# A two-layer transformer block on one core: the first expert layer moved between attention batches 5 and 6, experts' outputs sent by index, residual and norm inside the step loop

## The chip, the cores and the metric

The kernel runs on one core of a Trainium2 chip. A core has a matrix engine (TensorE, PE in the rows), a vector engine (DVE), a scalar engine (ACT), GpSimd (POOL), an engine that here only starts DMAs (SyncE, SP), and 16 DMA engines that move data between its on-chip memory and HBM. The engines run their own instruction streams and meet at semaphores. The metric is the device time of one execution in microseconds, as a median of three runs.

## The reference, cut to what matters

Sixteen sequences of 256 tokens with 128 features go through two layers, in float32. Both layers have the same frame:

```python
xn = _layernorm(x)
s = attention(xn)
g = _silu(experts(xn))
x = x + s * g
```

In layer 0, attention has 16 heads of 64 with normalised q and k, two null keys per head, an ALiBi bias and a causal mask (and a norm of its own ahead of it); the experts are 8, each token goes to the one with the largest logit, through `gelu(x @ W1[e] + b1[e]) @ W2[e] + b2[e]` with 512 hidden features. In layer 1, attention has one head of 128 with a causal mask, then a norm of `out + v` and a matrix `Wfc`; each token goes to two of 8 experts, with gates, and a capacity per expert. What matters for the order of the work: in a layer, attention and experts both depend on `xn` alone, and they meet only in the residual.

## The kernel before, in words

Tokens lie in 32 tiles of 128 (`NT`), two tiles to a sequence; a sequence is called a batch here. Each engine has its own hand-written program (`sync`, `gpsimd`, `tensor`, `scalar`, `vector`), so the order of the instructions on an engine is the order in the code. Long-lived buffers are `XN` (the normalised tokens, later the experts' outputs), `RA` (the doubly normalised, turned tokens; later x), and `RS_` (x at first, then attention's output); the rest is cut from one arena.

*Start.* SP loads x in two halves and the weights. DVE computes the statistics of x (`norm_stats`, L263), ACT normalises (`normalise_tiles`, L277), DVE takes statistics of the result, ACT normalises again, TensorE turns both results, ACT puts the turned ones into `XNT` and `RA`, and a DMA takes each batch's part of `RA` into `xa`. From the first result come the routing logits, masks, ranks and rows of the first expert layer, on TensorE and DVE.

*Layer-0 attention.* A step is one batch. It runs over 8 head pairs c. For a pair, TensorE makes scores (L840), DVE adds the bias and takes row maxima (`rows_max`, L1301), ACT takes the exponential (L1106), TensorE turns it (L855), DVE moves it out (L1310), TensorE weighs the values (L867). In the same step the ring, a pair of PSUM banks, serves twelve projection units (L824) of the batch after next and eight turns of q and k (L830) of the next. For those, POOL squares the raw q and k (L701), DVE sums the squares (L1223) and makes a first guess of the inverse root (`seeds`, L1230), POOL refines it by twelve small multiplications (`newton`, L711) and scales q and k (L716); it also scales the outputs of the batch before (`scale_out`, L731). SP sends the softmax denominators through HBM to spread them over partitions (`spread`) and loads the next `xa`. The steps 2 to 13 are six passes of a loop over two steps on TensorE.

*First expert layer.* `scatter_rows` (L405) sends a tile of `XN` by an indirect DMA on POOL to the rows of `expert_rows` that its tokens' experts own, six tiles behind each of the steps 10 to 13 and eight after. Between steps 14 and 15 `ffn_tensor`, `ffn_scalar`, `ffn_vector` and `ffn_sync` go over 23 blocks of 256 rows, each with one expert's weights, and SP stores a block's result to `expert_out`. After it, POOL gathers 32 tiles from there (L413).

*Between the layers.* After step 15: projection of the last batch, silu on ACT, product on POOL (L762), sum on DVE (L1401), norm, logits, masks, ranks, rows; then POOL scatters 64 tiles while TensorE runs layer 1's attention, one batch after the other.

*Second expert layer and end.* 39 blocks; then POOL gathers 64 tiles, while the norm of attention's output and `Wfc` are done; DVE mixes the two experts' rows with their gates (L1477, L1480), ACT takes silu, DVE multiplies (L1487) and adds to x (L1488), SP stores.

## Time and profile before

| quantity | value |
|---|---|
| median of three runs | 1234.08 us (1233.99 to 1237.33) |
| profiled execution, its own time | 1240.02 us |
| span of its records | 1238.2 us |
| busy: TensorE matmul, DVE, ACT, POOL | 1005.3, 682.7, 661.6, 612.2 us |
| start, until step 0 runs | 0 to 92.8 us |
| steps 0 to 14 | 92.8 to 697.2 us |
| first expert layer | 697.2 to 787.9 us |
| step 15 | 787.9 to 814.4 us |
| residual, norm, routing, layer-1 attention, scatter | 814.4 to 990.4 us |
| second expert layer | 990.4 to 1141.1 us |
| end | 1141.1 to 1238.2 us |

Times in the rows are microseconds from the span's start. A row of a timeline gives start, duration, engine, line of the kernel, operation, what it writes and reads, and how many instructions it stands for; in brackets stands how long the engine idled before it and what ended that. A boundary of a stage is the start of the first matmul that belongs to it, or the end of the last.

### The profile page before, as it was taken

How to read it: one execution, taken by the hardware profiler on the slowest of the kernel's cores; microseconds unless marked ns; L12 is line 12 of the kernel's file. 1: busy time of each engine (PE TensorE's matmuls, PEld its weight loads, DVE VectorE, ACT ScalarE, POOL GpSimd, SP SyncE). 2: the span in 40 equal slices, each digit the busy share in tenths (PEclk: the TensorE clock that was granted, in tenths of full speed). 3: DMA queues.
4: the chain of work that ended last, by engine and by line, in shares of the span. 5: the costliest groups of instructions: out<-in, count | busy, mean ns of one | idle time of the engine just before them, and what ended most of it. 6: DMA issues, size and time to landing. Idle time of an engine off the chain costs nothing.

```text
span 1238.2 us, 23519 instructions
## 1 busy us (share of the span) xinstructions
PE 1005.3 (81%) x6705; PEld 741.7 (60%) x6705; DVE 682.7 (55%) x2576; ACT 661.6 (53%) x1935; POOL 612.2 (49%) x720
## 2 busy tenths in 40 slices
PE   0698999999999999999999899923759299998300
PEld 0455566666666566666666699723748189998300
DVE  6748777667667676667677411526466112222653
ACT  4546766766677667665767545531324045544510
POOL 0365755665657565776787300374057710000775
PEclk9999999999999999999999999975579699999665
DMA  7300110111011101120112677260012357775122
GB/s 267 131 1 5 40 33 13 36 40 38 5 35 39 39 5 34 40 52 18 39 48 48 172 227 228 82 154 9 9 62 98 122 152 225 232 230 153 52 81 72
DMA packets 94860, 104.15 MB, mean 84 GB/s; under 512 B 9888, under 2 KB 81216, under 8 KB 94528
## 3 DMA queue, kind: packets, MB, share of 16 engines
q1 hardware_dynamic: 88640, 90.75, 26.0%
q0 software_dynamic: 6144, 12.60, 3.3%
q8 instruction: 22, 0.36, 0.1%
q14 instruction: 54, 0.44, 0.1%
HBM read 77.23 MB, written 21.89 MB: 80 GB/s over the span
## 4 chain that ended last, share of the span: by engine, by line
PE 57%; POOL 16%; issue 10%; DVE 8%; ACT 5%; DMA 2%; POOLq 0%; SPq 0%; DVEq 0%; ACTq 0%
PE bank L824 11%; PE bank L494 9%; PE bank L483 8%; PE bank L840 7%; POOL expert_rows L405 6%; PE bank L867 5%; POOL arena L413 5%; PE bank L855 4%; PE bank L830 4%; PE bank L892 4%; POOL XN L413 2%; ACT arena L1106 2%; DVE arena L1301 2%; POOL arena L711 1%; POOL arena L716 1%
## 5 line engine op out<-in xcount | busy, mean ns | idle before, releaser
L1106 ACT ACTIVATE arena<-arena 128x128 f32<-128x128 f32 (+1 forms) x512 | 226.8, 446 | 109.2 <-DVE arena L1301 109.0
L1301 DVE CUSTOM_DVE_ANT_0 arena<-bank,arena 128x128 f32<-128x128 f32 (+1 forms) x512 | 183.1, 413 | 144.5 <-PE bank L840 129.7
L701 POOL TENSOR_TENSOR arena<-arena 128x512 f32<-128x512 f32 x128 | 132.3, 1042 | 197.0 <-ACT arena L1090 185.7
L824 PE MATMUL bank<-arena 128*128 128x512 f32 x384 | 207.9, 631 | 6.2 <-ACT arena L1095 3.1
L413 POOL DMA_INDIRECT arena<-expert_out,slots x64 | 66.1, 1032 | 169.4 <-DMA expert_out<-arena 150.2
L1310 DVE COPY arena<-bank 128x384 f32<-128x384 f32 x256 | 130.2, 550 | 28.5 <-PE bank L855 28.0
L523 ACT ACTIVATE arena<-bank,arena 128x256 f32<-128x256 f32 x248 | 97.1, 476 | 85.3 <-PE bank L483 85.1
L405 POOL DMA_INDIRECT expert_rows<-XN,slots x96 | 93.8, 977 | 76.2 <-DVE slots L380 48.0
L1090 ACT ACTIVATE arena<-bank 128x512 f32<-128x512 f32 x192 | 113.0, 588 | 34.5 <-PE bank L824 34.4
L716 POOL TENSOR_TENSOR arena<-arena 128x512 f32<-128x512 f32 x128 | 130.3, 1053 | 1.3
L840 PE MATMUL bank<-arena 64*128 64x128 f32 (+1 forms) x1024 | 119.8, 353 | 9.8 <-DVE arena L1301 9.3
L543 DVE TENSOR_TENSOR arena<-bank,arena 128x256 f32<-128x256 f32 x62 | 26.3, 425 | 183.7 <-PE bank L494 180.8
L855 PEld LDWEIGHTS bank<-const,arena 128*128 128x128 f32 x768 | 91.1, 141 | 55.1 <-issue 55.0
L494 PEld LDWEIGHTS bank<-arena 128*128 128x128 f32 x992 | 120.2, 192 | 6.1 <-ACT arena L523 3.0
L494 PE MATMUL bank<-arena 128*128 128x128 f32 x992 | 120.9, 275 | 2.1 <-ACT arena L523 2.1
L483 PE MATMUL bank<-arena 128*128 128x256 f32 x496 | 119.1, 384 | 0.2 <-DVE arena L535 0.2
L867 PE MATMUL bank<-arena 128*64 128x256 f32 (+1 forms) x1024 | 112.6, 341 | 1.7 <-DVE arena L1310 1.2
L840 PEld LDWEIGHTS bank<-arena 64*128 64x128 f32 x1024 | 67.7, 188 | 64.8 <-issue 40.6
L855 PE MATMUL bank<-const,arena 128*128 128x128 f32 x768 | 105.7, 274 | 0.0
L867 PEld LDWEIGHTS bank<-arena 128*64 128x64 f32 x1024 | 62.6, 137 | 63.4 <-issue 40.8
L1106 ACT ACTIVATION_READ_ACCUMULATOR arena<-arena 128x1 f32 x512 | 97.4, 190 | 0.0
L483 PEld LDWEIGHTS bank<-arena 128*128 128x128 f32 x496 | 90.5, 192 | 10.8 <-DVE arena L535 0.8
(217 smaller groups left out, 1541.2 us busy)
## 6 DMA issues: line engine op xcount, KB each, us to landing
arena<-in_wp SPq DMA_DIRECT2D x62, 514.0 KB, 3.2
arena<-recip_rows SPq DMA_DIRECT2D x32, 512.0 KB, 6.6
arena<-expert_rows SPq DMA_DIRECT2D x62, 128.0 KB, 2.8
expert_out<-arena SPq DMA_DIRECT2D x62, 128.0 KB, 3.2
expert_rows<-arena SPq DMA_DIRECT2D x1, 4992.0 KB, 26.1
arena<-in_b SPq DMA_DIRECT2D x62, 64.0 KB, 3.5
arena<-in_alibi SPq DMA_DIRECT2D x1, 2048.0 KB, 10.1
arena<-RA SPq DMA_DIRECT2D x16, 128.0 KB, 2.1
```

The source lines that it names most:

```text
L405: pool.indirect_dma_start(xe[:, :], bass.IndirectOffsetOnAxis(ap=slots[:, k, i:i + 1], axis=0), XN[:, i, :], None, bounds_check=NBLK1 * BL ...
L413: pool.indirect_dma_start((GA[:, k, i, :] if layer else XN[:, i, :]), None, ye[0:rows, :], bass.IndirectOffsetOnAxis(ap=slots[:, k, i:i + ...
L483: mm = pe.matmul(HB[2 * (q % 2) + c // 2][:, (c % 2) * BLK:(c % 2 + 1) * BLK], wb[:, q, c * P:(c + 1) * P], xbT[:, q % 2, :], start=True, ...
L494: mm = pe.matmul(YB[p][:, t * D:(t + 1) * D], hT[:, p, c * BLK + t * P:c * BLK + (t + 1) * P], wb[:, q, DFF + c * D:DFF + (c + 1) * D], st ...
L701: pool.tensor_tensor(sq[:, i % 2], r, r, ALU.mult).then_inc(S["sq_done"], 1)
L716: pool.tensor_tensor(raw[:, t, 512 * k:512 * k + 512].rearrange("p (h d) -> p h d", d=DH), raw[:, t, 512 * k:512 * k + 512].rearrange("p ( ...
L824: mm = pe.matmul(RING[bnk][:, :], xa[:, p, t * P:(t + 1) * P], wqkv[:, 512 * k:512 * k + 512], start=True, stop=True)
L840: mm = pe.matmul(SBANK[k][:, P * t:P * t + n], qT[r:r + 64, p, c, t * P:(t + 1) * P], kT[r:r + 64, p, c, 0:n], start=True, stop=True)
L855: mm = pe.transpose(TBANK[k][:, P * j:P * j + P], SPb[:, c % 2, 384 * k + P * j:384 * k + P * j + P], ident)
L867: mm = pe.matmul(OB[64 * k:64 * k + 64, N * (c % 2) + P * j:N * (c % 2) + N], Vt[:, p, j, DH * h:DH * h + DH], PTb[:, c % 2, 384 * k + N * ...
L1106: ins = act.activation(w, w, ACT.Exp, bias=nm[:, p, 16 * t + h:16 * t + h + 1], scale=-1.0, accum_out=den[:, p, 16 * t + h:16 * t + h + 1])
L1301: ins = v.tensor_tensor_reduce(out=SPb[:, c % 2, 384 * k + P * t:384 * k + P * t + n], in0=SBANK[k][:, P * t:P * t + n], in1=alibi[:, h, N ...
```

## The change

*The start.* x comes in parts of 4, 12 and 16 tiles, the weights of q, k and v early. The second norm's mean and root are worked out from the first one's statistics (`norm_twice`), so that both results are made from x, the second one on DVE. The turned tokens of batches 0 and 1 go from PSUM straight into `xa`. All twelve projection units of batch 0 stand ahead of the logits, the ranks behind all first units.

```diff
-RING_FIRST = [("unit", u, 0) for u in range(8)] + [("qk", s, 0) for s in range(8)] + \
-             [("unit", u, 1) for u in range(8)] + [("unit", u, 0) for u in range(8, 12)]
+RING_FIRST = [("unit", u, 0) for u in range(NU)] + [("qk", s, 0) for s in range(8)] + \
+             [("unit", u, 1) for u in range(8)]
```

```diff
+            v.tensor_scalar(VE2[:, 0, s], MV[:, s, 1], EPS, None, ALU.add)
+            link(v.tensor_scalar(VE2[:, 1, s], MV[:, s, 1], 1.0 + EPS, EPS * EPS, ALU.mult, ALU.add))
+            rsqrt(v, link, RSTD2[:, :, s], VE2[:, :, s], T3[:, :, s], T4[:, :, s])
+            v.scalar_tensor_tensor(out=NMR2[:, :, s], in0=MV[:, s, 0].unsqueeze(1).to_broadcast([P, 2, n]), scalar=-1.0,
```

*The first expert layer's place.* The scatter stands behind steps 1 to 4, eight tiles each; the expert layer stands between steps 5 and 6 (`FB = 5`) and uses `XN`, `RS_` and `RA` for its weights, hidden values and results. `ffn_sync` orders the first weights after the scatter has landed.

```diff
             sp.wait_ge(S["owner_ready"], layer + 1)
-            for j in range(NBUF):
-                load_weights(j, j)
-            sp.wait_ge(S["scattered"], scattered)
-            if layer == 0:
-                sp.wait_ge(S["y_evac"], 2 * (NB - 2))
+            if layer:
+                sp.wait_ge(S["ttr_done"], NB * 16)
+                for j in range(NBUF):
+                    load_weights(j, j)
+                sp.wait_ge(S["scattered"], scattered)
+                sp.wait_ge(S["first0"], 16 * NT // 2)
+                sp.wait_ge(S["first1"], 16 * NT // 2)
+            else:
+                sp.wait_ge(S["scattered"], scattered)
+                for j in range(NBUF):
+                    load_weights(j, j)
             for j in range(NBUF):
                 load_rows(j, j)
```

*Outputs by index.* A row in the expert buffers has 129 numbers: the last is the token's id (`ROW`). A block copies its ids out, and POOL sends the block's two result tiles with indirect DMAs to the tokens' places (`ffn_send`); rows that no token owns carry an id out of bounds. For the second choices of layer 1 the id is raised by T, after the first choices of that half have landed. The gathers, and the stores by SP, are gone; at the end SP loads 16 pieces of 4 tiles.

```diff
+        def ffn_send(pool, layer, nblk, base):
+            yb, idx = FFNB[layer][5:7]
+
+            def send(j, q, i):
+                pool.wait_ge(S["ye_evac"], j + (base + 1))
+                pool.sem_inc(S["send_seen"], 1)
+                for t in range(2):
+                    pool.indirect_dma_start(
+                        yt[layer][:, :], bass.IndirectOffsetOnAxis(ap=idx[:, q, t:t + 1], axis=0), yb[:, q, t * D:(t + 1) * D], None,
+                        bounds_check=(1 + layer) * T - 1, oob_is_err=False).then_inc(S[f"sent{q}"], 16)
+
+            quads(pool, 0, nblk - 1, send)
```

The block's DVE part waits for the send of its result buffer, four blocks earlier, and copies the ids:

```diff
+            def evac_x(j, q, i):
                 v.wait_ge(S["xT_full"], j + (base + 1))
-                v.tensor_copy(xbT[:, p, :], XT[p][:, 0:BLK]).then_inc(S["xT_evac"], 1)
+                if layer or not isinstance(j, int) or j >= NBUF:
+                    v.wait_ge(S[f"sent{q}"], (i + counts[q]) * 32)
+                v.tensor_copy(idx[:, q, :], xb[:, q, :, D].bitcast(I32))
+                v.tensor_copy(xbT[:, q % 2, :], XT[q % 2][:, 0:BLK]).then_inc(S["xT_evac"], 1)
```

*Residual and norm in the loop.* In steps 6 to 15 a set of tiles gets its residual and second norm: sets 0 to 3 have 4 tiles, sets 4 to 11 two. SP loads x and the experts' outputs of the set, ACT takes exp(-g) and at the end of the step normalises, POOL multiplies (`gated`), DVE does the rest by pairs:

```diff
+            def x1_sum(m):
+
+                t, n = set_tiles(m), 2 * len(SETS[m])
+                v.wait_ge(S["neg_exp"], m + 1)
+                link(v.tensor_scalar(eg[:, m % 2, 0:n], eg[:, m % 2, 0:n], 1.0, None, ALU.add))
+                link(v.reciprocal(eg[:, m % 2, 0:n], eg[:, m % 2, 0:n]))
+                v.wait_ge(S["gated"], m + 1)
+                link(v.tensor_tensor(RS_[:, t], RS_[:, t], eg[:, m % 2, 0:n], ALU.mult))
+                link(v.tensor_tensor(xr[:, t], xr[:, t], RS_[:, t], ALU.add))
+
+            def x1_part(m, c):
+                i0, n = first_tile(m), 2 * len(SETS[m])
+                if c == 3:
+                    x1_sum(m)
+                if c == 4:
+                    row_stats(v, link, xr, i0, n)
+                if c == 5:
+                    root_begin(v, link, i0, n)
+                if c == 6:
+                    root_end(v, link, i0, n)
```

Sets 10 and 11 come after step 15, set 11 amid layer 1's attention. The fills of layer 1's buffers are cut in 12 parts and spread over steps 2 to 13. The steps 6 to 15 are written out on SP, POOL, ACT and DVE; TensorE's loops cover steps 2 to 5 and 8 to 13. Layer 1's logits go in two pieces, its masks come after attention batch 5, its ranks after batch 6; `Wfc` and the norm of attention's output come ahead of the second expert layer. At the end POOL scales the second choices (L860 of the kernel after) and multiplies s by silu (L866); DVE scales the first ones and adds.

POOL's steps, with the scatters, the gating, the sends and what follows:

```diff
+            pool.wait_ge(S["slots_ready"], 1)
+            for b in range(1, FB):
+                step(b, range(8 * (b - 1), 8 * b))
+            step(FB)
+            normalise(FB + 2)
+            ffn_send(pool, 0, NBLK0, 0)
+            for b in range(FB + 1, NB):
+                step(b, normalised=b == FB + 1)
+            gated(NB - FB - 1)
             scale_out(NB - 1, 1)
-            pool.wait_ge(S["y_evac"], 2 * NB)
-            for q in range(8):
+            gated(NB - FB)
```

The next rows are the order of instructions. POOL, a step with scatters, before: squares (L701), output scaling (L731), six scatters, then the newton rounds and the scaling of q and k of the next step.

```order
L716 TENSOR_TENSOR arena<-arena 128x512 x8
L701 TENSOR_TENSOR arena<-arena 128x512 x2
L731 TENSOR_TENSOR arena<-arena 128x512 x4
L701 TENSOR_TENSOR arena<-arena 128x512 x6
L405 DMA expert_rows<-XN,slots 9984x128 x6
L711 TENSOR_TENSOR arena<-arena 128x64 x12
L716 TENSOR_TENSOR arena<-arena 128x512 x8
```

And in the kernel after, where squares are L771, output scaling L801, the scatter L464, newton L781 and q/k scaling L786; this is step 1:

```order
L781 TENSOR_TENSOR arena<-arena 128x64 x12
L786 TENSOR_TENSOR arena<-arena 128x512 x8
L771 TENSOR_TENSOR arena<-arena 128x512 x2
L801 TENSOR_TENSOR arena<-arena 128x512 x4
L771 TENSOR_TENSOR arena<-arena 128x512 x6
L464 DMA expert_rows<-XN,slots 5888x129 x8
L781 TENSOR_TENSOR arena<-arena 128x64 x12
L786 TENSOR_TENSOR arena<-arena 128x512 x8
```

Eight scatters now stand ahead of the newton rounds, and the step is the second, not the eleventh.

DVE in pair 3 of a step, before: the moved-out probabilities (L1310), the null scores of the next batch (L1282 to L1290), and the next pair's row maxima (L1301).

```order
L1310 COPY arena<-bank 128x384 x2
L1282 TENSOR_TENSOR arena<-bank,arena 128x32 x2
L1287 SCALAR_TENSOR_TENSOR arena<-arena,const 128x64
L1290 TENSOR_REDUCE arena<-arena 128x32
L1301 ISA arena<-bank,arena 128x128
L1301 ISA arena 128x1
L1301 ISA arena<-bank,arena 128x256
```

In the kernel after, in step 6, where these are L1462, L1434 to L1442 and L1453, and the set's sum is L1497 to L1501:

```order
L1462 COPY arena<-bank 128x384 x2
L1434 TENSOR_TENSOR arena<-bank,arena 128x32 x2
L1439 SCALAR_TENSOR_TENSOR arena<-arena,const 128x64
L1442 TENSOR_REDUCE arena<-arena 128x32
L1497 TENSOR_SCALAR arena<-arena 128x512
L1498 RECIPROCAL arena<-arena 128x512
L1500 TENSOR_TENSOR RS_<-RS_,arena 128x512
L1501 TENSOR_TENSOR RA<-RA,RS_ 128x512
L1453 ISA arena<-bank,arena 128x128
L1453 ISA arena 128x1
L1453 ISA arena<-bank,arena 128x256
```

Four operations over 512 columns, one of them a reciprocal, have come between the null scores and the next row maxima. Four statistics with four aggregations, seven and nine small operations stand in the same way behind pairs 4, 5 and 6.

POOL from the scatter of layer 1 to the end of the program, before: scatters L405, a fill with zeros, and gathers L413.

```order
L762 TENSOR_TENSOR RS_<-RS_,XN 128x512 x8
L405 DMA expert_rows<-XN,slots 9984x128 x64
L765 MEMSET arena 128x8192
L413 DMA arena<-expert_out,slots 128x128 x64
L86 UNCONDITIONAL_BRANCH
```

After: scatters L464 in halves with the ids raised between (L851), sends L525, and the products of the end (L860, L866).

```order
L464 DMA expert_rows<-XN,slots 9984x129 x32
L851 ISA
L851 TENSOR_SCALAR XN<-XN 128x16
L464 DMA expert_rows<-XN,slots 9984x129 x16
L851 TENSOR_SCALAR XN<-XN 128x16
L464 DMA expert_rows<-XN,slots 9984x129 x16
L473 UNCONDITIONAL_BRANCH
L473 ISA
L525 DMA expert_out<-arena 8448x128 x2
L522 REGISTER_ALU
L525 DMA expert_out<-arena 8448x128 x2
```

The 64 gathers behind the expert layer have become two sends in each block, and products follow them.

## Rows read from the trace of the kernel before

**Rows 1.** The page, section 4: the chain that ended last, share of the span by engine.
```profile
PE 57%; POOL 16%; issue 10%; DVE 8%; ACT 5%; DMA 2%; POOLq 0%; SPq 0%; DVEq 0%; ACTq 0%
```

**Rows 2.** Windows by stage: length, busy us (count) by engine, clock, DMA share, GB/s.
```profile
0.00:92.80 92.80, 50.72 (x257) 33.44 (x258) 55.44 (x275) 46.62 (x96) 31.46 (x50) 0.98 0.39 133
92.80:697.20 604.40, 587.58 (x4059) 378.98 (x4058) 428.09 (x1579) 409.40 (x1336) 392.39 (x494) 0.99 0.16 36
697.20:787.90 90.70, 87.16 (x599) 81.11 (x598) 18.31 (x47) 43.69 (x98) 4.95 (x4) 1.00 0.68 201
...
814.40:990.40 176.00, 91.64 (x477) 79.01 (x477) 79.78 (x319) 47.63 (x130) 96.97 (x92) 0.68 0.26 77
990.40:1141.10 150.70, 148.65 (x1014) 138.81 (x1014) 30.39 (x79) 73.93 (x166) 3.30 (x1) 0.99 0.67 203
1141.10:1238.20 97.10, 14.89 (x96) 13.16 (x96) 51.58 (x199) 24.92 (x50) 66.06 (x64) 0.61 0.24 67
```

**Rows 3.** Timeline of TensorE, last matmuls of five steps: start, duration, operation, count.
```profile
380.87 0.38 PE L880 MATMUL bank<-const,arena 128*48 128x128 f32 x2
...
420.70 0.38 PE L880 MATMUL bank<-const,arena 128*48 128x128 f32 x2
...
462.17 0.38 PE L880 MATMUL bank<-const,arena 128*48 128x128 f32 x2
...
543.62 0.38 PE L880 MATMUL bank<-const,arena 128*48 128x128 f32 x2
...
584.03 0.38 PE L880 MATMUL bank<-const,arena 128*48 128x128 f32 x2
```

**Rows 4.** Timeline of TensorE, first projection and first expert block [idle before <-releaser].
```profile
43.44 10.20 PE L824 MATMUL bank<-arena 128*128 128x512 f32 x16 [2.15 <-DMA arena<-RA]
...
699.08 0.91 PE L476 MATMUL bank<-const,arena 128*128 128x128 f32 x4 [1.87 <-DMA arena<-expert_rows]
```

**Rows 5.** Groups of DVE by shape: count | busy us, mean ns | idle before, releaser.
```profile
L266 DVE BATCH_NORM_STATS2 small<-RS_ 128x6 f32<-128x128 f32 x32 | 6.4, 277 | 9.6 <-DMA RS_<-in_L_attn_x 9.6
...
L269 DVE BATCH_NORM_AGGREGATE small<-small 128x2 f32<-128x6 f32 x128 | 9.5, 151 | 0.3
...
L1324 DVE RECIPROCAL arena<-arena 128x32 f32<-128x32 f32 x16 | 5.6, 353 | 0.5
...
L1436 DVE RECIPROCAL arena<-arena 128x2 f32<-128x2 f32 x16 | 2.5, 155 | 0.0
...
L1488 DVE TENSOR_TENSOR RA<-RA,RS_ 128x512 f32<-128x512 f32 x8 | 5.5, 692 | 0.3
...
L258 DVE TENSOR_SCALAR small<-small 128x16 f32<-128x16 f32 x18 | 3.5, 196 | 0.6
```

**Rows 6.** Timeline of POOL at five places.
```profile
62.09 8.59 POOL L716 TENSOR_TENSOR arena<-arena 128x512 f32<-128x512 f32 x8
...
374.09 4.62 POOL L711 TENSOR_TENSOR arena<-arena 128x64 f32<-128x64 f32 x12 [3.72 <-DVE arena L1236]
...
573.60 1.01 POOL L405 DMA_INDIRECT expert_rows<-XN,slots  x1 [0.15 <-issue]
...
580.99 4.63 POOL L711 TENSOR_TENSOR arena<-arena 128x64 f32<-128x64 f32 x12
...
905.25 1.05 POOL L405 DMA_INDIRECT expert_rows<-XN,slots  x1 [48.02 <-DVE slots L380]
...
985.79 0.97 POOL L405 DMA_INDIRECT expert_rows<-XN,slots  x1 [0.30 <-issue]
...
1143.88 1.05 POOL L413 DMA_INDIRECT arena<-expert_out,slots  x1 [150.18 <-DMA expert_out<-arena]
```

**Rows 7.** The page, section 6: DMA issues, count, KB each, us to landing.
```profile
arena<-expert_rows SPq DMA_DIRECT2D x62, 128.0 KB, 2.8
```

**Rows 8.** Timeline of DVE, one pair's row maxima and the end.
```profile
364.47 0.35 DVE L1301 CUSTOM_DVE_ANT_0 arena<-bank,arena 128x128 f32<-128x128 f32 x1 [2.41 <-PE bank L840]
...
1230.70 0.88 DVE L1477 TENSOR_SCALAR arena<-arena,small 128x128 f32<-128x128 f32 x4 [6.92 <-DMA arena<-expert_out,slots]
```

More of the change, by code:

```diff
@@ L1375, in _ @@
             SUMS = {2: (0,), 3: (1,), 4: (2, 3), 5: (4, 5), 6: (6, 7)}
[L1376 to L1377 removed]
+            for i in range(4):
                 sums(1, i)
```

850 lines of the change are left out of this document (485 added, 365 removed).

## The prediction

> **What bounds the kernel now.** I read the chain of waits first [rows 1], then the busy times by stage [rows 2], then the places that the change touches. The chain gives TensorE 57%, but POOL 16% and the issue of instructions 10%; such shares are means over stages with different limits. The stages [rows 2] show where: in the attention steps 0 to 14 (92.8 to 697.2) TensorE is busy 587.6 of 604.4 us and DVE only 428; in the first expert layer 87 of 91; in the second 149 of 151. These three are TensorE's. Three others are not: the start (TensorE 51 of 93), the stretch between step 15 and the second expert layer (92 of 176) and the end (15 of 97). So work pulled into the steps is cheap only while DVE and POOL still deliver in time, and work taken out of the three loose stretches is worth its full length.
>
> A step of 8 head pairs lasts 39.83 us (380.87 to 420.70), and 41.47 where the loop branches back (420.70 to 462.17) [rows 3]. A step with six scatters on POOL, without a branch, lasts 40.41 (543.62 to 584.03): 0.58 more.
>
> **The change, part by part.** The terms are differences of the profiled execution, whose span is 1238.2 us.
>
> *Start.* The first projection waits until 43.44 for xa, which went through RA and a DMA [rows 4]; DVE first waits 9.6 us for half of x, and a tile's statistics cost 0.28 and 0.15 us [rows 5]. After, the first part of x is an eighth, so lands in about 4 us; statistics, root and turn for four tiles are some 8 more (an estimate from 4 x 0.43 and some thirty small operations and turns of about 0.2); the first unit starts at about 12 and POOL's q/k scaling, now 62.09 to 70.7 [rows 6], ends at about 42. But the routing work (16 tiles on ACT, logits, eight units of batch 1, ranks) now comes behind it: where 22 us lie today between 70.7 and 92.8, I put 33. That gives 75.6. Batch 1's normalising starts later against step 0, 3 back. Net -15. Bounds: TensorE's own 50.7 us of work from 12 on would end at 63 (-29, not reachable, since ranks come last); if only the x arrival gains, -6. I keep -22 to -6.
>
> *Scatter of the first layer.* It moves from steps 10 to 13 (six each) and the 8 after step 14 to steps 1 to 4, eight each. POOL idles 3.72 us before the newton rounds in a plain step; with six scatters from 573.60 to 580.99 it idles not at all [rows 6], and that step is 0.58 longer. Two more at 1.28 add 2.56, all of it late: 3.1 per step, 12.6 for four, less about 2 that leaves the old steps: +10 (5 where the branch of the loop hides some, 13 with none hidden). What is late next is TensorE's turning of q and k, which takes the scaled tiles in order; newton cannot be passed on POOL's queue.
>
> *Where the first expert layer starts.* Today SP orders its weights in step 14, and at 699.08 TensorE waits 1.87 us for the rows alone [rows 4]. In the new code SP orders weights only after step 5's last projection unit, and the rows behind eight weight DMAs. A load of 128 KB of rows takes 2.8 us to land [rows 7], one of weights is four times as large and three more go with it: I take +5 (3 to 8). Step 6 then waits for the last sends, the reload of x and the gating of set 0: +3. In the loops over steps TensorE passes a branch less often: -2, by 1.65 each (41.47 less 39.83).
>
> *Gated residual and norm in the loop.* Ten of twelve sets go through DVE during steps 6 to 15. Prices [rows 5]: RECIPROCAL costs 353 ns for 32 columns and 155 for 2, so 6.6 ns a column: 512 columns 3.5 us, 256 columns 1.8. A product and an add of 128x512, 0.69 each. Statistics 4 x (0.28 + 0.15). Sixteen small operations at 0.2. One add of a constant, no dearer than a product; 0.4 taken. A set of four tiles: 0.4 + 3.5 + 1.4 + 1.7 + 3.2 = 10.2 us, on a DVE that is busy 71% of the steps [rows 2], so has some 11.6 idle in 39.83. That idle time is in pieces: 2.41 us before the row maxima of one pair is a large one [rows 8]. The burst behind pair 3's null scores is 5.3 us against some 2.6 that are free there, so 2.7 are late; statistics 0.2; the two halves of the root 1.0 and 1.5: 5.4 a step, four steps. A set of two tiles: 7.1 in all, 2.3 late, five steps. The last step takes 4. Sum 21.6 + 11.5 + 4 = +37, taken as +36. Bounds: if a RECIPROCAL of 512 columns costs as much as a product of that size (0.69), the first burst fits and half is left, +17; if nothing at all is hidden, 4 x 10.2 + 5 x 7.1 + 4 = +80. I stay near the value from the pieces of idle time.
> The rows show 6.6 ns a column between 2 and 32 columns. The Trainium skill, "VectorE: DVE Perf Modes", section "First, the fixed hardware budget", says Reciprocal is an iterative divide with a repeat count of 8; by that, an estimate, 512 columns at 0.96 GHz take 4.3 us instead of 3.5, and this sum would be some 5 us higher. [...]
>
> *Between step 15 and the second expert layer.* Today scale_out, projection, gating and the whole residual and norm stand behind 32 gathers; the first scatter starts at 905.25, 91 us after step 15 ends, and 64 of them, 1.28 apart (80.54 / 63), last until 986.8 [rows 6]; the expert layer starts at 990.4. After, only sets 10 and 11 are left, and seven of eight logits groups can go at once. From step 15's end: by estimates from the same stretch today 12 us for the last reciprocals and scaling, 5 projection, 13 gating, residual and norm, 4 turn and logits, 19 masks and ranks, and about 20 of attention steps that stand between them in DVE's order: the first scatter at +73. The scatters stay 64 with the same spacing (second choices follow first choices that landed long before). So -17. Bounds -30 (attention steps all hidden) and -5 (DVE's order holds the ranks back).
>
> *Second expert layer.* 150.7 us for 39 blocks, 3.86 each. POOL gets two indirect DMAs a block, 2.56 by the scatters' spacing: hidden. 0.
>
> *End.* 97.1 us today: 64 gathers from 1143.88 on [rows 6], and DVE's last group waits until 1230.70 for them [rows 8], 1.36 us each. After: two sends 2.6, landing and the first loads 2.8 each by the nearest row [rows 7], a little more for loads of twice the size, so 6.5; then POOL's 16 products of 128x512 at 1.07 (8.59 / 8, the q/k scaling [rows 6]) to 1.3, about 20; the last sum and store 5: 34. So -63, between -67 and -55.
>
> Sum: -15 + 10 + 5 + 3 - 2 + 36 - 17 + 0 - 63 = -43. Span 1195; the profiled execution, 1240.02, would be 1197. The median of the runs, 1234.08, stands 5.9 under it, so the forecast is **1191 us**.
>
> **Rivals.**
> *A. The residual's work is hidden.* The burst of 5.3 us becomes 2.5 and fits the 2.41 that DVE waits for TensorE; the term is 17 instead of 36: 1172. For it: DVE has 11.6 us idle a step. Against it: the slope of 6.6 ns.
> *B. DVE becomes the bound of steps 6 to 9* and three quarters of each set are late: the term is 60 (of 80): 1215. For it: 28.2 + 10.2 is 38.4 of 39.83, with an order fixed by hand. Against it: pieces of idle time do take some.
> *C. POOL's sends govern both expert layers (slower than before).* A block's two sends must both leave before the next block's result is sent; above 1.9 us a send, POOL and not TensorE sets the pace of 62 blocks. For it: in these stages the DMA engines are busy 0.67 to 0.68 of the time against 0.16 in the steps where scatters were priced [rows 2], and the first gather of the end took 1.05 us, the last scatter 0.97 [rows 6]. To eat 43 us takes 0.7 us a block, so 2.2 us a send instead of 1.28; at 2.35 the time is 1191 + 62 x (4.7 - 3.8) = 1247. Against it: the scatter spacing is the queue's issue, the same here, and the store of 128 KB that leaves is as much traffic as comes.
> *D. The start gains nothing* because routing is only moved behind the projections: 1206.
>
> **How the numbers follow.** Forecast 0.55 (alone 1180 to 1203), A 0.15, B 0.15, C 0.05, D 0.10. The range 1165 to 1218 takes in A, B and D with the bounds of start, scatter and the stretch after step 15. About 0.3% (4 us) is what a measurement can tell from no change. Faster 0.93, same 0.02, slower 0.05: slower is C alone, same the cases where B and D meet a weak gain before the second expert layer.
>
> **What would show it.** In the profile after: TensorE's first projection near 12 instead of 43, the first steady step before 80; steps 2 to 5 near 43 us, steps 6 to 9 near 45, 10 to 14 near 42; RECIPROCAL 128x512 near 3.5 us; a gap of 5 us ahead of the first expert block; first scatter of layer 1 about 73 us after step 15; blocks of 3.75 us in both expert layers with POOL idle between sends; 34 us from the last block's sum to the end. The prediction is wrong if blocks stretch beyond 4 us, if steps 6 to 9 exceed 50, or if POOL's products at the end take far over 1.3 each.

## The result, and the profile after

The changed kernel is slower by 1.7%: the median of nine runs is 1255.87 us (1251.71 to 1264.07), against 1235.60 for the kernel before in ten runs. The ratio is 1.0171, with a 95% interval of 1.0149 to 1.0193. The prediction was 1191 us, with a range of 1165 to 1218 and a chance of 0.05 for slower. The profiled execution has a span of 1253.8 us, 15.6 more than before.

The page of the kernel after, section 4, share of the chain by engine; it answers [rows 1]:

```profile
PE 50%; DVE 19%; POOL 9%; ACT 9%; issue 8%; DMA 3%; SPq 1%; POOLq 0%; DVEq 0%; ACTq 0%
```

DVE has gone from 8% to 19%, POOL from 16% to 9%. The windows by stage tell where. Columns: length, then busy us (count) of PE, PEld, DVE, ACT, POOL, then clock, DMA share, GB/s. The first three windows are the start; then come the gap ahead of the first expert layer, that layer, step 6, steps 7 to 9, steps 10 to 13, steps 14 and 15, the stretch to the first scatter of layer 1, the stretch to the second expert layer, that layer, and the end.

```profile
0.00:30.00 30.00, 15.34 (x36) 6.29 (x36) 19.26 (x87) 13.01 (x25) 9.35 (x18) 1.00 0.99 269
30.00:60.00 30.00, 24.31 (x120) 22.21 (x121) 21.36 (x93) 20.43 (x43) 11.25 (x19) 0.62 0.54 64
60.00:87.00 27.00, 23.13 (x104) 17.07 (x104) 11.67 (x34) 7.89 (x16) 8.06 (x8) 0.75 0.02 6
...
347.75:357.75 10.00, 0.22 (x3) 0.03 (x1) 0.42 (x1) 0.00 (x0) 6.48 (x7) 0.51 0.86 254
357.75:449.24 91.49, 88.71 (x599) 82.26 (x599) 20.95 (x70) 43.62 (x98) 41.76 (x43) 0.98 0.66 186
449.24:505.10 55.86, 47.02 (x291) 29.24 (x292) 38.84 (x136) 29.71 (x94) 24.98 (x32) 0.91 0.17 43
505.10:649.50 144.40, 126.02 (x824) 78.98 (x823) 116.76 (x402) 87.86 (x282) 79.17 (x100) 0.95 0.26 52
649.50:822.80 173.30, 160.84 (x1097) 102.30 (x1096) 141.03 (x515) 112.76 (x368) 102.53 (x133) 1.00 0.27 52
822.80:888.60 65.80, 59.03 (x447) 41.61 (x446) 55.77 (x220) 40.57 (x148) 15.88 (x16) 0.92 0.22 45
888.60:967.00 78.40, 56.80 (x324) 50.37 (x324) 45.21 (x162) 19.94 (x56) 6.30 (x6) 0.82 0.07 14
967.00:1054.40 87.40, 42.85 (x251) 38.22 (x252) 46.55 (x206) 30.40 (x80) 63.24 (x66) 0.73 0.29 79
1054.40:1204.70 150.30, 148.79 (x1014) 138.59 (x1014) 35.49 (x116) 73.84 (x166) 73.02 (x75) 0.99 0.68 199
1204.70:1253.80 49.10, 0.00 (x0) 0.00 (x0) 27.67 (x25) 5.04 (x8) 27.59 (x20) 0.54 0.48 128
```

In the attention steps of the kernel before TensorE was busy 0.97 of the time [rows 2]; in steps 7 to 9 it is now 126.02 of 144.40, which is 0.87. DVE is at 0.81 there, so no engine is full: they wait for one another in turn. The second expert layer has not moved, at 150.3 us against 150.7.

Cut at the same places in both traces, the terms of the prediction's sum stand so against what was measured (spans; minus is faster):

| term | predicted | measured | miss |
|---|---|---|---|
| start, to the end of step 0 (136.99 to 133.5) | -15 | -3.5 | +11.5 |
| scatter in steps 1 to 5 (202.4 to 214.1) | +10 | +11.7 | +1.7 |
| start of the first expert layer, and the layer (88.8 to 91.5) | +5, 0 | +7.9, +2.6 | +5.5 |
| steps 6 to 15 (383.5 to 439.4): wait in step 6, branches, residual | +3 -2 +36 | +55.9 | +18.9 |
| step 15 to the second expert layer (176.4 to 165.8) | -17 | -10.6 | +6.4 |
| second expert layer | 0 | 0 | 0 |
| end (97.5 to 49.1) | -63 | -48.4 | +14.6 |
| sum | -43 | +15.6 | +58.6 |

Taken apart by steps, the 55.9 are 14.4 in step 6 (8.4 were forecast: 5.4 for its set and 3 for the wait), 23.2 in steps 7 to 9 (16.2), 9.7 in steps 10 to 13 (9.2) and 8.5 in steps 14 and 15 (6.3); the 2 us that fewer branches should have saved do not show.

**Why the residual costs 56 and not 37.** Steps 7 to 9 show most of it. The timeline of DVE in step 7 of the kernel after, around pair 3: null scores, then the set's sum, then the next pair's row maxima:

```profile
522.71 0.22 DVE L1442 TENSOR_REDUCE arena<-arena 128x32 f32<-128x64 f32 x1
522.96 0.91 DVE L1497 TENSOR_SCALAR arena<-arena 128x512 f32<-128x512 f32 x1
523.91 3.35 DVE L1498 RECIPROCAL arena<-arena 128x512 f32<-128x512 f32 x1
527.29 0.69 DVE L1500 TENSOR_TENSOR RS_<-RS_,arena 128x512 f32<-128x512 f32 x1
528.02 0.69 DVE L1501 TENSOR_TENSOR RA<-RA,RS_ 128x512 f32<-128x512 f32 x1
528.92 0.35 DVE L1453 CUSTOM_DVE_ANT_0 arena<-bank,arena 128x128 f32<-128x128 f32 x1 [0.21 <-DVE RA L1501]
```

ACT and TensorE in the same stretch:

```profile
523.42 0.60 ACT L1234 ACTIVATE arena<-bank 128x512 f32<-128x512 f32 x1 [1.05 <-PE bank L968]
529.72 0.40 ACT L1224 ACTIVATE arena<-arena 128x128 f32<-128x128 f32 x1 [5.71 <-DVE arena L1453]
...
530.62 0.57 ACT L1208 ACTIVATE arena<-bank 128x512 f32<-128x512 f32 x1
```

```profile
526.42 0.60 PE L931 MATMUL bank<-const,arena 128*128 128x128 f32 x4
531.24 1.12 PE L925 MATMUL bank<-arena 128*128 128x512 f32 x2 [4.22 <-ACT arena L1208]
```

The burst itself is about as dear as it was priced: the four operations from L1497 to L1501 take 5.64 us, against 5.3. What the forecast lacked is the way that the delay takes. ACT takes the exponential (L1224) and the evacuation of a projection bank (L1208) in one fixed order. While it waits 5.71 us for the late row maxima, the bank behind them stays full, and the next projection unit on TensorE, which has nothing to do with the residual, waits 4.22. Between 531 and 537 the granted clock is then 0.72 on average, while it stands at 1.00 from 505 to 531 and from 537 to 560. Over steps 7 to 9 TensorE's 824 matmuls are busy for 126.02 us, against 119.12 for as many in steps 7 to 9 before and 121.30 in the run e_recip below, whose clock is 1.00; so some 5 to 7 of the 23.2 us are the lower clock, and the rest is waiting. The waits over steps 7 to 9 of the kernel after (us in total, times, longest):

```profile
ACT arena L1224 <- DVE arena L1453: 41.5, 15, 6.3
...
PE bank L925 <- ACT arena L1208: 12.6, 3, 4.8
```

**Why the start gained so little.** The first projection unit runs at 12.75, and the q/k scaling on POOL ends at 42.11, as expected (12 and 42). But TensorE's granted clock, 1.00 in all three windows of the start before, is 0.62 from 30 to 60 and 0.75 from 60 to 87. (Both kernels begin slowly, though the windows say 1.00 there: the first matmuls of the projection start some 0.85 us apart, before from 43.44 to 48.69, after from 12.75 to 16.30, and then 0.43 apart. What differs is the second fall.) Cut finer, the windows of the kernel after show what stands ahead of that fall:

```profile
28.00:32.00 4.00, 1.77 (x8) 1.13 (x8) 3.90 (x13) 4.00 (x12) 2.18 (x7) 0.82 1.38 145
32.00:48.00 16.00, 15.43 (x72) 14.40 (x72) 15.38 (x67) 7.20 (x13) 9.64 (x14) 0.51 0.84 99
```

TensorE was busy 1.77 us of the 4 from 28 to 32, waiting for ACT and DVE; from 32 to 48 it was busy 15.43 of 16 us and ran at 0.51, the lower of its two levels (1.2 GHz).

**Why the end is 49 and not 34.** DVE and POOL in the kernel after (timeline, two engines):

```profile
1215.88 0.69 DVE L1665 TENSOR_TENSOR arena<-arena 128x512 f32<-128x512 f32 x1 [1.00 <-POOL arena L860]
...
1218.64 1.66 DVE L1665 TENSOR_TENSOR arena<-arena 128x512 f32<-128x512 f32 x1 [1.00 <-POOL arena L860]
...
1244.47 0.69 DVE L1670 TENSOR_TENSOR RA<-RA,RS_ 128x512 f32<-128x512 f32 x1 [1.15 <-POOL RS_ L866]
```

```profile
1214.34 1.44 POOL L860 TENSOR_TENSOR arena<-arena,small 128x512 f32<-128x512 f32 x1 [5.42 <-DMA arena<-expert_out]
...
1221.17 1.71 POOL L866 TENSOR_TENSOR RS_<-RS_,arena 128x512 f32<-128x512 f32 x1
...
1242.86 1.58 POOL L866 TENSOR_TENSOR RS_<-RS_,arena 128x512 f32<-128x512 f32 x1 [2.02 <-ACT arena L1359]
```

Sends and landing took 9.6 us after the last block (priced 9.1). Then POOL's products last 30.1 us, from 1214.34 to 1244.44, where 20 were priced: they take 1.44 to 1.71 each (one takes 1.26), and most of DVE's operations beside them 1.4 to 1.75 instead of 0.69, so that each engine also waits for the other. The Trainium skill, "SBUF — State Buffer", section "SBUF: two separate sides", states a rule for this: a GpSimd operation that reads the on-chip memory (SBUF) and a DVE operation with two inputs from it share a pair of ports, and whichever starts first holds the pair for its whole instruction. The trace agrees, 0.69 with POOL idle and 1.66 beside POOL's product. SP's wait for the last store is over at 1247.65. The trace's records also hold a closing drain of GpSimd, an instruction that is not counted as busy, from 1242.83 to 1253.53. It ends 9.1 us after POOL's last product, and it ends the span, 6.1 us behind the last store.

### The profile page after: what moved, and what is told of

Same layout as the page of the kernel before. It is cut to its first block, busy times and chain, and to the rows that moved or that the text cites. A ratio compares the mean times of both kernels' runs of the same rounds, so it can differ in the third digit from the quotient of the medians.

```text
span 1253.8 us, 22578 instructions
## 1 busy us (share of the span) xinstructions
PE 1035.7 (83%) x6707; PEld 761.8 (61%) x6707; DVE 759.0 (61%) x2710; ACT 652.6 (52%) x1920; POOL 652.1 (52%) x770
## 4 chain that ended last, share of the span: by engine, by line
PE 50%; DVE 19%; POOL 9%; ACT 9%; issue 8%; DMA 3%; SPq 1%; POOLq 0%; DVEq 0%; ACTq 0%
PE bank L925 9%; PE bank L562 8%; PE bank L551 8%; POOL expert_rows L464 6%; PE bank L941 5%; ACT arena L1224 4%; PE bank L931 4%; PE bank L968 4%; DVE arena L1453 4%; PE bank L956 3%; DVE arena L1498 2%; PE bank L993 2%; PE bank L885 2%; DVE arena L1462 2%; ACT arena L1208 2%
## 5 line engine op out<-in xcount | busy, mean ns | idle before, releaser
L1224 ACT ACTIVATE arena<-arena 128x128 f32<-128x128 f32 (+1 forms) x512 | 226.8, 446 | 161.3 <-DVE arena L1453 161.2
L771 POOL TENSOR_TENSOR arena<-arena 128x512 f32<-128x512 f32 x128 | 133.2, 1049 | 227.5 <-ACT arena L1208 217.5
L1453 DVE CUSTOM_DVE_ANT_0 arena<-bank,arena 128x128 f32<-128x128 f32 (+1 forms) x512 | 183.1, 413 | 107.9 <-PE bank L941 104.2
L925 PE MATMUL bank<-arena 128*128 128x512 f32 x384 | 214.2, 647 | 35.4 <-ACT arena L1208 22.9
L1462 DVE COPY arena<-bank 128x384 f32<-128x384 f32 x256 | 130.8, 550 | 39.4 <-PE bank L956 38.3
L941 PE MATMUL bank<-arena 64*128 64x128 f32 (+1 forms) x1024 | 123.6, 361 | 8.3 <-DVE arena L1453 5.3
L786 POOL TENSOR_TENSOR arena<-arena 128x512 f32<-128x512 f32 x128 | 129.4, 1047 | 1.3
L1208 ACT ACTIVATE arena<-bank 128x512 f32<-128x512 f32 x192 | 112.6, 587 | 33.4 <-PE bank L925 33.2
L464 POOL DMA_INDIRECT expert_rows<-XN,slots x96 | 94.1, 980 | 66.4 <-DVE slots L436 37.1
L956 PEld LDWEIGHTS bank<-const,arena 128*128 128x128 f32 x768 | 93.7, 144 | 56.3 <-issue 55.0
L525 POOL DMA_INDIRECT expert_out<-arena x78 | 76.3, 978 | 81.9 <-DVE arena L612 70.0
L941 PEld LDWEIGHTS bank<-arena 64*128 64x128 f32 x1024 | 69.8, 193 | 65.4 <-issue 43.3
L956 PE MATMUL bank<-const,arena 128*128 128x128 f32 x768 | 109.1, 280 | 0.0
L925 PEld LDWEIGHTS bank<-arena 128*128 128x128 f32 x384 | 61.1, 199 | 65.4 <-ACT arena L1208 33.3
L1224 ACT ACTIVATION_READ_ACCUMULATOR arena<-arena 128x1 f32 x512 | 97.4, 190 | 0.0
L801 POOL TENSOR_TENSOR arena<-arena 128x512 f32<-128x512 f32 x64 | 79.9, 1280 | 29.8 <-DMA arena<-recip_rows 29.8
L931 PE MATMUL bank<-const,arena 128*128 128x128 f32 x512 | 83.4, 293 | 12.7 <-POOL arena L786 11.4
L1369 DVE TENSOR_REDUCE arena<-arena 128x8 f32<-128x512 f32 x128 | 83.4, 679 | 11.9 <-POOL arena L771 11.9
L781 POOL TENSOR_TENSOR arena<-arena 128x64 f32<-128x64 f32 x192 | 60.3, 314 | 57.5 <-DVE arena L1382 43.6
L592 ACT ACTIVATE arena<-bank,arena 128x256 f32<-128x256 f32 x156 | 61.0, 475 | 53.1 <-PE bank L551 53.0
```

What stands on the lines that cost most here:

```text
L464: pool.indirect_dma_start(xe[layer][:, :], bass.IndirectOffsetOnAxis(ap=slots[:, k, i:i + 1], axis=0), XN[:, i, :], None, bounds_check=(NB ...
L771: pool.tensor_tensor(sq[:, i % 2], r, r, ALU.mult).then_inc(S["sq_done"], 1)
L786: pool.tensor_tensor(raw[:, t, 512 * k:512 * k + 512].rearrange("p (h d) -> p h d", d=DH), raw[:, t, 512 * k:512 * k + 512].rearrange("p ( ...
L925: mm = pe.matmul(RING[bnk][:, :], xa[:, p, t * P:(t + 1) * P], wqkv[:, 512 * k:512 * k + 512], start=True, stop=True)
L931: mm = pe.transpose(RING[bnk][:, P * c:P * c + P], raw[:, t, 512 * k + P * c:512 * k + P * c + P], ident)
L941: mm = pe.matmul(SBANK[k][:, P * t:P * t + n], qT[r:r + 64, p, c, t * P:(t + 1) * P], kT[r:r + 64, p, c, 0:n], start=True, stop=True)
```

## The experiments

All but two (c_all and c_best) are single runs; their spans are compared with 1253.8. The code of the start is the same in most of them, and its step 0 ended between 131.4 and 134.4, so a difference of 1.5 us in one stretch means nothing. The kernel after itself took 1251.71 to 1264.07 us, so what an edit is worth is read from the stretches that it touches; of a whole time several microseconds can lie elsewhere.

**e_recip: the division made small.** It leaves out most of the silu's division (8 of 128 columns of each tile are divided).

```diff
-link(v.reciprocal(eg[:, m % 2, 0:n], eg[:, m % 2, 0:n]))
+link(v.reciprocal(eg[:, m % 2, 0:n, 0:8], eg[:, m % 2, 0:n, 0:8]))
```

> The changed kernel, with the reciprocal of a set taken over 8 of every 128 columns only; the other columns keep 1+exp(-g) undivided, so this part of the computation is left out. RECIPROCAL 128x512 cost 3.35 us in four steps and 128x256 1.75 us in eight; it should cost about 0.35 and 0.25. Theory (the burst on DVE behind pair 3 is on the path: it holds up the next row maxima, ACT waits for them, and TensorE for ACT's emptying of the ring): steps 7 to 9, now 47.9 us each, fall by 3 us of reciprocal and up to 1.5 of lowered clock to 43 to 45; steps 10 to 13, now 43.4, to about 41.8; the whole kernel -18 to -25 us. Rival (the steps are long from the sum of all that DVE got, or from ACT's and POOL's share, not from this burst): steps 7 to 9 stay at 47 or fall by under 1 us.

1232.54 us; the span falls by 23.1 to 1230.7. Window over steps 7 to 9 of this run, and TensorE at the place of the 4.22 us above:

```profile
502.00:635.20 133.20, 121.30 (x822) 76.64 (x823) 108.51 (x400) 87.81 (x282) 79.04 (x100) 1.00 0.27 56
```

```profile
525.24 1.13 PE L925 MATMUL bank<-arena 128*128 128x512 f32 x2 [0.96 <-ACT arena L1208]
```

The clock is 1.00 again. Steps 7 to 9 lose 11.0 us, for 9.0 of division taken away (3 x 3.0): what the burst delays costs more than its own length. Steps 6 to 15 lose 19.2, so 36.7 of the 55.9 remain with hardly any division left: the wait in step 6 and the other operations of the sets cost as much as the prediction gave to all of it. How the 36.7 divide among them is shown only for step 6 (e_gate).

**e_tanh: the same function without a division.** silu(g) is g/2 (1 + tanh(g/2)); two DVE operations stand in place of four.

```diff
-act.activation(eg[...], XN[:, set_tiles(m), 0:D], ACT.Exp, scale=-1.0)
+act.activation(eg[...], XN[:, set_tiles(m), 0:D], ACT.Tanh, scale=0.5)
...
-link(v.tensor_scalar(eg[...], eg[...], 1.0, None, ALU.add))
-link(v.reciprocal(eg[...], eg[...]))
-link(v.tensor_tensor(RS_[:, t], RS_[:, t], eg[...], ALU.mult))
-link(v.tensor_tensor(xr[:, t], xr[:, t], RS_[:, t], ALU.add))
+link(v.scalar_tensor_tensor(out=RS_[:, t], in0=eg[...], scalar=1.0, in1=RS_[:, t], op0=ALU.add, op1=ALU.mult))
+link(v.scalar_tensor_tensor(out=xr[:, t], in0=RS_[:, t], scalar=0.5, in1=xr[:, t], op0=ALU.mult, op1=ALU.add))
```

> The changed kernel, with silu written as g/2 (1 + tanh(g/2)): ACT takes tanh instead of the exponential, DVE does (1 + t) times the gated product and half of it plus x, two operations instead of four, with no reciprocal. DVE loses 0.91 + 3.35 us in each set of 4 tiles and 0.62 + 1.75 in each of two. Theory (the burst is on the path at one for one, and more through the clock): steps 7 to 9 from 48.1 to 42 to 44 us, steps 10 to 13 from 43.4 to 41 to 42.5, whole kernel -25 to -33 (the run without most of the reciprocal gave -23). Rival (ACT loads another table for tanh in each step, 16 times and more, and steps get longer): steps 7 to 9 over 46.

1231.66 us, span 1229.8: -24.0, just short of the expected -25 to -33. Steps 7 to 9 take 44.2, 44.7 and 43.8, as in e_recip, though add and product are gone too: the two fused operations took 1.25 and 1.41 us in the mean. Each ran beside an operation of POOL, as the slow ones at the end did; how long they take alone no run shows. ACT loaded its tables 17 times, as often as in the kernel after, and not at all in steps 7 to 9, so the rival's reloads did not come.

**e_gate: set 0 gated later.** In step 6, exp(-g) of the first set moves behind pair 2, and its gating on POOL behind the first two squares of that step.

```diff
-if c == 0 and x1 is not None:
+if c == (2 if x1 == 0 else 0) and x1 is not None:
...
-if b > FB:
+if b > FB + 1:
     gated(b - FB - 1)
...
+if b == FB + 1:
+    gated(0)
```

> The changed kernel, with ACT's exponential of set 0 behind pair 2 instead of pair 0 of step 6, and POOL's gating of set 0 behind the first two squares. Theory (step 6 costs 55.9 us from the last block's sum to its end, because ACT and POOL stand at the load of set 0, which lands 8.7 us after the last block, and DVE idles 7.5 us for them): that stretch falls to 47 to 50, the wait of 4.1 us of TensorE at 460 goes, whole kernel -6 to -9. Rival (the wait is only moved: ACT stands at pair 2 as long, since sends, order and load come one after the other): under 2 us less.

1244.49 us. The stretch from the last expert block to the end of step 6 falls from 55.9 to 51.0, just short of the expected 47 to 50. The whole falls by 11.1, more than the expected 6 to 9, but only these 4.9 lie where the edit is; some 2 lie in the unchanged start, for one. What it removes, in the kernel after (ACT and, behind it, TensorE):

```profile
457.90 0.63 ACT L1241 ACTIVATE arena<-XN 128x512 f32<-128x512 f32 x1 [3.93 <-DMA XN<-expert_out]
```

```profile
460.13 1.55 PE L925 MATMUL bank<-arena 128*128 128x512 f32 x2 [4.06 <-ACT arena L1213]
```

Again a wait on ACT's queue that is not TensorE's own stops TensorE a few instructions later.

**e_scatter: eight scatters between the squares.** They stand one by one ahead of POOL's squares, no longer as a block ahead of newton.

```diff
...
-squares(..., range(2, NQ))
-scatter_rows(pool, 0, 0, tiles, "scattered")
+squares(..., range(2, NQ), tiles[2:8])
+scatter_rows(pool, 0, 0, tiles[8:], "scattered")
```

> The changed kernel, with the eight scatters of steps 1 to 4 put one by one ahead of the eight squares of the step instead of behind them all. POOL waits 1.3 to 2.1 us before most squares for ACT's emptying of the ring, and a scatter takes 1.28. Theory (what the scatters cost is that newton stands behind eight of them in a row, 11.4 us of TensorE's waits for POOL in steps 2 to 5): TensorE's waits for q/k scaling fall to under 3 us, steps 2 to 5 to 40 to 41.5 us from 42.5 to 44.2, whole kernel -8 to -11. Rival (the scatters delay the squares themselves, so sums and seeds come later by as much): steps 2 to 5 stay within 1 us of now.

Steps 1 to 5 take 40.2, 40.2, 39.9, 40.0 and 39.2 us, against 39.9, 44.3, 42.5, 43.9 and 43.5: the place of the scatters in POOL's queue was the whole cost. Step 5 ends 15 us earlier; 11.9 arrive at the end (1243.73 us), as steps 6 to 15 were 5.8 longer in this run; why stays open.

**e_early: the first experts' weights earlier.** SP orders weights and rows at the start of step 5, each block's rows right behind its weights.

```diff
+if b == FB:
+    ffn_sync(sp, 0, NBLK0, 0, 16 * NT)
 next_xa(b, b % 2)
...
```

> The changed kernel, with SP ordering the first four blocks' weights and rows of the first expert layer at the start of step 5 (behind the landing of the scatter), ahead of the load of the next xa. Theory (the 10.2 us between step 5's last matmul and the first block are the order on SP alone, and TensorE's clock, 0.51 in that gap, costs 2 to 3 more in the first blocks): the gap falls to 2 to 3 us, the first expert layer from 91.5 to about 89, the whole kernel -9 to -11. Rival (the loads wait for the scatter's landing or run slowly beside step 5, or step 5 is held up by the later xa): gap over 7 us, or step 5 longer by as much.

TensorE at the start of the first expert layer, in the kernel after and then in this run:

```profile
357.75 1.09 PE L544 MATMUL bank<-const,arena 128*128 128x128 f32 x4 [9.78 <-DMA arena<-expert_rows]
```

```profile
347.94 1.11 PE L547 MATMUL bank<-const,arena 128*128 128x128 f32 x4 [0.51 <-DVE arena L1491]
```

The gap is gone; the layer got no shorter (92.9 us against 91.5), though the expectation had it 2 to 3 shorter: its clock is 0.53 in the first 7 us, against 0.72 in the kernel after, so the gap alone is not what lowers it. The whole falls by 8 us, to 1247.63; 9 to 11 were expected.

**e_fill: TensorE kept busy in the start.** Seventeen matmuls (the expectation says 19) into an unused bank, 34 instructions of 0.59 us in the trace, stand where TensorE waited for the logits' inputs.

```diff
+def filler(n):
+    for _ in range(n):
+        pe.matmul(OB[:, :], ident, wqkv[:, 0:512], start=True, stop=True)
...
+FILL, FILL2, FILL3 = {1: 4, 4: 5}, {1: 2}, {1: 2, 5: 4}
```

> The changed kernel, with 19 dummy matmuls (128x512, into a PSUM bank not yet in use) put on TensorE ahead of its waits in the first routing logits. In the changed kernel TensorE stood still for parts of 26.6 to 32.6 us and its granted clock fell to 0.50 from 32 to 48 and again from 60 to 71, while before it was at 1.00 there. Theory (the start gained 3.5 us and not 15 because TensorE did its work behind the q/k scaling at the lower clock): the clock stays at or near 1.00 until 87 us, step 0 ends at 122 to 127 instead of 133.5, whole kernel -7 to -11. Rival (DVE's and ACT's order holds the start; a faster TensorE only waits longer): step 0 ends within 2 us of 133.5.

1246.42 us, span 1244.6. The windows of the start in this run:

```profile
30.00:60.00 30.00, 29.29 (x180) 21.25 (x178) 21.24 (x93) 21.80 (x45) 11.21 (x18) 1.00 0.53 61
60.00:87.00 27.00, 23.03 (x104) 14.49 (x103) 16.04 (x48) 10.66 (x28) 13.17 (x22) 0.81 0.02 5
```

The clock is 1.00 between 30 and 60, and step 0 ends at 126.7, 6.8 earlier, by adding work. That is more than half of the 11.5 by which the term "Start" missed; the clock from 60 on is still 0.81, where 1.00 was expected.

**e_tail: POOL out of the end.** ACT scales the second choices, DVE does the rest.

```diff
-pool.tensor_tensor(GA[:, 1, sl], GA[:, 1, sl], G2W[:, sl]..., ALU.mult)
+ins = act.activation(GA[:, 1, i], GA[:, 1, i], ACT.Copy, scale=G2W[:, i:i + 1])
...
-pool.tensor_tensor(RS_[:, sl], RS_[:, sl], GA[:, 0, sl], ALU.mult)
+link(v.tensor_tensor(RS_[:, sl], RS_[:, sl], GA[:, 0, sl], ALU.mult))
```

> The changed kernel, with POOL out of the end: ACT scales the second choices by their gates, tile by tile; DVE does gate and sum in one operation a tile, the product and the sum. Theory (POOL and DVE slow each other there: DVE operations of 128x512 took 1.4 to 1.75 us instead of 0.69, POOL's 1.44 to 1.71 instead of 1.05): all DVE operations of 128x512 at 0.69 again, the stretch from the last block's sum to the end falls from 48.7 to 38 to 41 us. Rival (the 16 loads of 256 KB, 12.9 us to order and 5.1 to land, or the chain through ACT, set the end): within 3 us of 48.7.

From the last block's sum to the end 35.6 us instead of 49.1, below the 38 to 41 expected; 1242.97 in all. DVE, two of its rows there:

```profile
1222.48 0.68 DVE L1665 TENSOR_TENSOR RS_<-RS_,arena 128x512 f32<-128x512 f32 x1
1223.20 0.69 DVE L1666 TENSOR_TENSOR RA<-RA,RS_ 128x512 f32<-128x512 f32 x1
```

DVE does POOL's products as well and is done earlier, since its own no longer take 1.4 to 1.75. POOL's last instruction is now a send; the drain of GpSimd ends at 1218.7, long before the last store.

**e_drain: POOL's last two products given to DVE**, the rest of the end left as it is.

```diff
-if q:
+if q and q < 6:
     product(q - 1)
-product(7)
```

> The changed kernel, with the last two products of the end on DVE instead of POOL, so that POOL's last operation is the scaling of the last second choices, about 3.5 us earlier. In the trace of the changed kernel POOL's last product ends at 1244.4, the last store lands by 1248, and POOL's closing drain ends at 1253.5, 9 us behind the product. Theory (that drain ends the kernel): the end comes about 9 us behind POOL's last operation, wherever the last store is; POOL's last operation ends near 1239 to 1241 and the span at 1248 to 1251, whole kernel -3 to -6. Rival (the 6 us behind the last store belong to something else): span minus last store stays 5 to 6 us, whole kernel within 2 us.

1247.79 us. POOL's last operation ends at 1235.01, its drain at 1244.09, 9.1 us later as in the kernel after, and no longer last: the span now ends 0.2 us behind the last store, and not 6.1. The gain of 8.3 was more than the 3 to 6 expected. Of it, 7.6 lie in the end: 5.9 are the drain, and 1.7 are a last store that comes earlier.

**e_order: layer 1's routing ahead of its attention.** The projection of the last batch, set 11, masks and ranks stand ahead of attention batch 0 on TensorE, DVE and ACT.

```diff
 second_layer_norm(NB - FB - 1)
+second_layer_norm(NB - FB)
+tokens1(NT // 4 - 1, bank[0])
 evac_qk1(0)
 ...
-second_layer_norm(NB - FB)
```

> The changed kernel, with the last projection, set 11, the last logits, masks, ranks and rows of layer 1 ahead of all of layer 1's attention instead of between its batches 3 and 10. Theory (the first scatter starts 78 us after step 15 and not 73 or less because DVE and TensorE do seven attention batches ahead of it, about 3.6 us each, though all 64 scatters, 82.7 us, stand behind it): first scatter 50 to 56 us after step 15, attention and Wfc fit beside the scatters, whole kernel -20 to -27. Rival (attention, norm and Wfc then end last, or the routing waits for DMA and clock rather than for the batches): -10 or less.

1236.29 us, -19.3, just short of the expected -20 to -27. The first scatter leaves 54.4 us after step 15 instead of 78.4, as expected, and the last 24 us earlier; but the second expert layer starts only 13 us sooner against step 15; another 4 of the 19.3 lie ahead of step 15's end, where the edit changes nothing. TensorE ahead of that layer, in this run:

```profile
1027.02 2.04 PE L1136 MATMUL bank<-arena 128*128 128x128 f32 x8 [9.10 <-DVE RS_ L1642]
...
1036.85 0.66 PE L544 MATMUL bank<-const,arena 128*128 128x128 f32 x4 [0.78 <-DVE RS_ L1642]
```

The last scatter's instruction ended at 1022.36. What ends last now is the norm of attention's output with the gates on DVE: a new wait took part of what the removed one gave. The rival named that wait, but its -10 or less for the whole did not come.

**c_all: six edits at once** (e_tanh, e_early, e_scatter, e_gate, e_tail, e_fill); the lines where two of them meet:

```diff
-ring_use(b, ("unit", i, 2)), range(2))
+ring_use(b, ("unit", i, 2)), range(2), tiles[0:2])
+if b == FB + 1:
+    gated(0)
```

> The changed kernel with all six edits: tanh in place of exponential and reciprocal, first blocks' loads at the start of step 5, scatters between the squares, set 0 later in step 6, POOL out of the end, dummy matmuls in the start. Theory (the edits work in stretches that follow each other, so their gains add): 28 + 7 + 12 + 13 + 7 + 9 = 76 us under the changed kernel, so a span near 1178 and a ratio to the kernel before of about 0.953. Rival (once one wait goes, the next takes its place): half of it, 1216, ratio 0.984.

1179.94 us (1176.95 to 1186.63), ratio to the kernel before 0.9544 (0.9502 to 0.9585), so 4.6% faster than before. The span is 1184.8, 69.0 under the kernel after; the six alone had given 24.0 + 8.0 + 11.9 + 11.1 + 12.7 + 9.2 = 76.9. Nine tenths add up. The profiled run was the slowest of the four; between the medians lie 75.9 us, so nearly all of it adds up, and the causes are largely separate.

**c_best: c_all with e_order, and the set's two operations behind two pairs.**

```diff
+if c == 2 and FB + 1 + m < NB and m:
+    x1_sum(m, 0)
 if c == 3:
-    x1_sum(m)
+    x1_sum(m, 0 if FB + 1 + m >= NB or not m else 1)
```

> The six edits together (1179.9 us), with layer 1's routing ahead of its attention, and the two operations of a set's sum on DVE behind pairs 2 and 3 instead of both behind pair 3, from step 7 on. Theory (stretches one behind the other; the burst is smaller): 22 to 27 less from the routing, 2 to 6 from the split, so 1148 to 1156 us, a ratio to the kernel before near 0.932. Rival (with the scatters earlier, attention and Wfc end last): 1165 or more.

1166.01 us (1161.80 to 1169.08), ratio 0.9432 (0.9403 to 0.9461), the fastest here; 1148 to 1156 were expected, and the rival's 1165 came. Steps 7 to 9 take 43.3, 43.0 and 42.8, against 45.1, 44.0 and 43.8 in c_all, and each still some 2.7 more than before; ahead of the second expert layer TensorE waits for the norm:

```profile
967.92 2.05 PE L1138 MATMUL bank<-arena 128*128 128x128 f32 x8 [8.92 <-DVE RS_ L1657]
```

## Why the prediction was wrong, point by point

- **What bounds the kernel** was read rightly: the steps were TensorE's, and work put into them was cheap only while DVE and POOL delivered in time. The sums then did not follow that sentence far enough.
- **Gated residual and norm in the loop** is the largest miss, together with the wait in step 6: +37 predicted, +55.9 measured. The prices held: the reciprocals took 3353 ns for 512 columns and 1753 for 256, against 3.5 and 1.8 us forecast, and DVE is busy some 10.9 us more per step (116.76 in steps 7 to 9, against 83.95 in three steps before), against 10.2. By the rule of the Trainium skill that the prediction quoted ("VectorE: DVE Perf Modes", section "First, the fixed hardware budget") the estimate was 4.3 us; the trace has 3.35, and that decides. What failed is the step from idle time to lateness: 5.4 us a step were called late, and 7.7 were (23.2 / 3). DVE's burst was set against DVE's own idle pieces; but behind it stand ACT, in order, the projection bank and TensorE (rows at 523 to 531), and the clock is lower after the idle time. e_recip shows it: without the long burst the clock is 1.00 and TensorE's wait 0.96 instead of 4.22. Step 6 missed by nearly as much, 14.4 for 8.4: ACT's exponential and POOL's gating stood in their queues at the load of set 0, and the +3 for that wait was too small; e_gate gets 4.9 back. The groups of two tiles did not miss in steps 10 to 13, 9.7 for 4 x 2.3 = 9.2.
- **Start**: the first projection and the q/k scaling came when forecast and the gain did not, -3.5 for -15. (42 and 33 make 75, not the 75.6 of the working; the term of -15 is not touched by it.) The working has no term for a clock below 1.00 between 30 and 87; e_fill gets 6.8 back by keeping TensorE busy. What holds the clock at 0.81 from 60 on was not tried.
- **End**: -48.4 for -63. The term missed two things: DVE and POOL slow each other, so that the products took 30.1 instead of 20, and GpSimd's closing drain ends behind the last store, so that the last sum and store took 9.3 with it instead of 5. e_tail takes away both, and 13 us go; e_drain shows the drain's share, 5.9.
- **Scatter of the first layer**, +11.7 for +10, was right in mechanism and nearly in size.
- **Where the first expert layer starts**: +7.9 for +5, and the layer itself 2.6 longer, for which the prediction has no term. SP's orders for the weights of four blocks run from 345.61 to 351.9, and the first rows, ordered behind them at 351.93, land at 357.61: 5.7 us later, where a landing was priced at 2.8 [rows 7]. e_early shows that this order is the whole gap (0.51 us are left). The layer's own 2.6 stay open; its clock is 0.72 in the first 7 us, where it was 1.00 before.
- **Between step 15 and the second expert layer**: -10.6 for -17. The first scatter leaves at +78.4 instead of +73; the rest behind it is right within 2 us.
- **Second expert layer**: 0 and 0. Rival C is refuted: sends are 0.98 us long and 1.28 apart at a DMA share of 0.68.
- **The rivals.** A fell with the price of the reciprocal, 3.35 us. B named three quarters of each set as late, and that is what steps 7 to 9 show (7.7 of 10.2), though not because DVE is the bound: it is busy 0.81. D came near in its number (1206 against 1191 is a start of no gain, and 3.5 were gained), not in its reason alone, as e_fill gains 6.8 without moving the routing. B and D together make 1230, and the end and the small terms the rest. All misses lie on one side, and the range was too narrow for their sum.

No single step turned the sign: with -15 at the start, the kernel would still be some 4 us slower; with either the steps 6 to 15 or the end at its predicted price, it would be within 4 us of the kernel before.

## What to carry to other kernels

Work moved into a stage that one engine bounds is to be priced by the chain behind it: who waits in order for the delayed result, and what else stands in that queue, down to the bounding engine and its clock. Wide operations there are to be cut up, as c_best did with the set's sum, or put where the queue waits anyway, as e_scatter did at almost no cost in the steps where they stand. And where several unknowns all come from fuller queues, their errors can have one sign, as all seven terms here missed to the slow side or not at all, so the range should hold their sum.
